# The diagonals of B in a selective scan: filled through DRAM instead of multiplied on GpSimd

### What is the reference?

```python
A = -jnp.exp(A_log)
delta = jax.nn.softplus(x @ W_d1.T @ W_d2.T + b_d2)
Bt = x @ W_Bm.T
Ct = x @ W_Cm.T
def step(h, inp):
    x_t, d_t, b_t, c_t = inp
    h = jnp.exp(d_t[:, :, None] * A) * h + (d_t * x_t)[:, :, None] * b_t[:, None, :]
    y = jnp.einsum('ben,bn->be', h, c_t)
    return (h, y)
```

### Which lines change?

GpSimd builds no diagonals any more. For each batch and each half of the partitions DRAM holds a region in which one diagonal is a line of constant stride. At the head of the program, after the weight loads, the regions are filled with zeros (8 transfers, 1 MB each). When the values of a pair of batches stand in `bT`, SyncE writes them in 16-byte pieces (4 states) to their places, 1024 pieces per transfer, waits until the first four transfers are done, and reads 2 MB per batch back into `M`. The matmuls wait for that transfer instead of for GpSimd. `M` now lives through both stages, and the split weights of the first stage lie in its second buffer. The comb and its load are gone.

```diff
@@ attention, sync, after the weight loads
+            diag.zero(eng, dram["zeros"])
@@ scan_inputs
-        w_high, w_low = ({name: sb(f"{name}_{n}", [P, KD, EI], F32R) for name in ("m_in", "m_skip")} for n in ("high", "low"))
+        room = keep.M[:, 1, :, :, :].rearrange("p q k f -> p (q k f)").rearrange("p (a b k e) -> p a b k e", a=2, b=2, k=KD)
+        w_high, w_low = ({name: room[:, a, n, :, :] for n, name in enumerate(("m_in", "m_skip"))} for a in range(2))
@@ scan_inputs, sync
                 if i == 0:
                     for m in range(2):
                         keep.load_c(eng, m)
+                    eng.wait_ge(keep.diag.zeroed, 16 * 2 * B)
+                bt_r.now(eng, i, 1)
+                for b in range(2 * i, 2 * i + 2):
+                    keep.diag.write(eng, b, keep.bT)
+                if i == 0:
+                    eng.wait_ge(keep.diag.written, 16 * 4)
+                    keep.load_m(eng, 0)
+                    sk_ps.now(eng, 1, 3)
+                    keep.load_m(eng, 1)
@@ new
+class Diagonals:
+    def __init__(self, nc):
+        self.dram = nc.dram_tensor("diag_scratch", (B, 2, TB * (ROW + NS // NQ)), F32, kind="Internal").ap()
+        self.zeroed = nc.alloc_semaphore("m_diag_zeroed")
+        self.written = nc.alloc_semaphore("m_diag_written")
+    def region(self, b, g):
+        return self.dram[b:b + 1, g:g + 1, :].rearrange("a c f -> (a c f)")
+    def zero(self, eng, zeros):
+        for b in range(B):
+            for g in range(2):
+                eng.dma_start(self.region(b, g).rearrange("(t f) -> t f", t=TB),
+                              zeros.to_broadcast((TB, ROW + NS // NQ))).then_inc(self.zeroed, 16)
+    def write(self, eng, b, bT):
+        n = NS // NQ
+        for g in range(2):
+            places = self.region(b, g).rearrange("(t f) -> t f", t=TB)[:, 0:ROW].rearrange("t (c s) -> t c s", c=NQ * NBLK)
+            eng.dma_start(places[:, :, 0:n], bT[g * TB:(g + 1) * TB, b, :, :, :].rearrange("p q k n -> p (q k) n"))\
+               .then_inc(self.written, 16)
@@ Keep
+    def load_m(self, eng, b):
+        for g in range(2):
+            rows = self.diag.region(b, g)[0:TB * ROW].rearrange("(t f) -> t f", f=ROW)
+            eng.dma_start(self.M[g * TB:(g + 1) * TB, b % 2, :, :, :].rearrange("p q k f -> p (q k f)").bitcast(F32), rows)\
+               .then_inc(self.m_in[b % 2], 16)
@@ scan, sync
-            eng.dma_start(comb[:, :], dram["comb"]).then_inc(comb_in, 16)
             keep.load_c(eng, 2)
+            eng.wait_ge(keep.diag.written, 16 * 2 * B)
             for m in range(3, 2 * B):
                 b, half = (m - 3) // 2, (m - 3) % 2
+                if half and b + 2 < B:
+                    eng.wait_ge(u_r, (b + 1) * KE * NQ)
+                    keep.load_m(eng, b + 2)
@@ scan, gpsimd
-            eng.wait_ge(comb_in, 16)
-            diagonals(0, 0)
             product(2)
-            diagonals(0, 1)
             product(3)
...
-                if b + 1 < B and j % 8 in (2, 4):
-                    diagonals(b + 1, j % 8 // 2 - 1)
@@ scan, tensor, inputs(k)
-                if e == 0 and q % 2 == 0:
-                    eng.wait_ge(m_r, 2 * b + q // 2 + 1)
+                if e == 0 and q == 0:
+                    eng.wait_ge(keep.m_in[b % 2], 32 * (b // 2 + 1))
```

More of the change, by code:

```diff
@@ L48 @@
 NQ = 4
+ROW = S * NS
 @contextmanager
@@ L317, in load_weights, with attention @@
         eng.dma_start(tile[(slice(None),) * len(tile.shape)], dram[name]).then_inc(sem, 16)
-def attention(nc, nm, w, split, dram):
+def attention(nc, nm, w, split, dram, diag):
     with ExitStack() as ctx:
@@ L1442, in _, with __init__ @@
                     delta(i, e)
+class Diagonals:
[16 more added lines that the diff above has]
+               .then_inc(self.written, 16)
 class Keep:
-    def __init__(self, ctx, nc, w):
+    def __init__(self, ctx, nc, w, diag):
+        self.diag = diag
         sb, _ = buffers(ctx, nc)
@@ L1459, in __init__ @@
         self.c_in = [nc.alloc_semaphore(f"m_c_in{i}") for i in range(3)]
+        self.M = sb("m_b_diag", [P, 2, NQ, NBLK, TB * n], F32R)
+        self.m_in = [nc.alloc_semaphore(f"m_diag_in{i}") for i in range(2)]
         self.c_dram = nc.dram_tensor("c_scratch", (NS, T), F32, kind="Internal").ap()
@@ L1483, in scan @@
         hb = sb("m_h", [P, NB, NN, S])
-        M = sb("m_b_diag", [P, 2, NQ, NBLK, TB * NN], F32R)
+        M = keep.M
         ST = sb("m_dxT", [P, KE, NBLK, 2, P], F32R)
-        comb = sb("m_comb", [P, TB])
         room = nm.XN[:, :, :, :].rearrange("p b h f -> p (b h f)")
@@ L1497, in scan @@
         sem = lambda n: nm.sems.new(n)
-        dec_r, u_r, h_r, p_r, y_r, m_r = (sem(f"m_{n}_r") for n in ("decay", "u", "h", "p", "y", "diag"))
+        dec_r, u_r, h_r, p_r, y_r = (sem(f"m_{n}_r") for n in ("decay", "u", "h", "p", "y"))
         dx_r, twice_r, high_r, low_r, tp_r = (sem(f"m_{n}") for n in ("dx_r", "dx_twice", "dxT_high", "dxT_low", "dxT_ps_r"))
-        yT_r, o_r, x_r, comb_in = (sem(f"m_{n}") for n in ("yT_r", "o_r", "x_r", "comb_in"))
+        yT_r, o_r, x_r = (sem(f"m_{n}") for n in ("yT_r", "o_r", "x_r"))
         part_r, whole_r, swapped = (sem(f"m_{n}") for n in ("y_part_r", "y_whole_r", "y_swap_r"))
@@ L1758, in _, with selective_scan @@
                 out_product(B - 1, h, LAST_O[h], range(KE - 1, KE))
-def selective_scan(nc, nm, w, dram):
+def selective_scan(nc, nm, w, dram, diag):
     with ExitStack() as ctx:
-        keep = Keep(ctx, nc, w)
+        keep = Keep(ctx, nc, w, diag)
         scan_inputs(nc, nm, w, dram, keep)
@@ L2151, in build @@
         late = weights(ctx, nc, LATE)
+        diag = Diagonals(nc)
         with ExitStack() as parts:
@@ L2157, in build @@
                 w = weights(first, nc, EARLY) | late
-                attention(nc, nm, w, split, dram)
+                attention(nc, nm, w, split, dram, diag)
                 nm.sems.next_phase()
@@ L2166, in build @@
         for phase in PHASES[:max(upto - 3, 0)]:
-            phase(nc, nm, late, dram, *([out] if phase is experts else []))
+            phase(nc, nm, late, dram, *([out] if phase is experts else [diag] if phase is selective_scan else []))
             nm.sems.next_phase()
@@ L2186, in layout @@
     out = {
-        "comb": (np.arange(P)[:, None] % TB == np.arange(TB)[None, :]).astype(np.float32),
+        "zeros": np.zeros((1, ROW + NS // NQ), np.float32),
         "part_masks": np.where(low_rows, -1, 0).astype(np.float32),
```

### Where does the old version spend its time?

The page is one execution under the profiler, slowest core; times in us unless marked ns, Lnnn a source line. Parts: engine busy times, 40 slices in busy tenths (PEclk is TensorE's granted clock), DMA queues, the critical chain, the costliest instruction groups (busy, mean ns, idle before and its releaser), DMA issues. The chain is left out here.

```text
span 857.0 us, 14762 instructions
## 1 busy us (share of the span) xinstructions
PE 731.5 (85%) x5216; PEld 583.6 (68%) x5216; DVE 529.1 (62%) x1045; ACT 426.5 (50%) x870; POOL 358.0 (42%) x208
## 2 busy tenths in 40 slices
PE   5889997544999398748999989977799999999997
PEld 4677775543788374235676767755678888888886
DVE  5655564766678577359799989936444434444443
ACT  3535443774443365778576767533433333334331
POOL 2510030311053402059999999831043444333333
PEclk9989999776999779869899999999799999999999
DMA  9200000000000001320040402001164334343421
GB/s 335 96 1 2 2 2 2 1 1 0 1 1 1 2 0 24 78 52 1 19 81 2 99 1 51 1 1 56 38 160 118 101 113 119 95 128 90 124 67 49
DMA packets 21394, 45.28 MB, mean 53 GB/s; under 512 B 2459, under 2 KB 11931, under 8 KB 20700
## 3 DMA queue, kind: packets, MB, share of 16 engines
q1 hardware_dynamic: 21340, 44.56, 18.4%
HBM read 43.31 MB, written 1.25 MB: 52 GB/s over the span
## 5 line engine op out<-in xcount | busy, mean ns | idle before, releaser
L1644 DVE TENSOR_TENSOR_SCAN m_h<-m_decay,m_u 128x256 f32<-128x256 f32 x256 | 152.2, 665 | 11.7 <-PE m_u L1693 6.7
L1968 POOL TENSOR_TENSOR e_act<-e_gated,e_share_rows 128x512 f32<-128x512 f32 x56 | 91.1, 1628 | 160.5 <-DVE e_gated L2133 136.4
L1541 ACT ACTIVATE m_decay<-m_deltaT,m_A 128x256 f32<-128x256 f32 x256 | 107.9, 497 | 12.9 <-DVE m_h L1644 12.6
L1609 POOL TENSOR_TENSOR m_h<-m_h,m_C 128x2048 f32<-128x2048 f32 x24 | 109.3, 4574 | 8.9 <-DVE m_h L1644 8.8
L2133 DVE TENSOR_TENSOR e_gated<-e_silu,e_up 128x512 f32<-128x512 f32 x56 | 38.4, 687 | 103.2 <-ACT e_silu L2070 80.8
L1693 PE MATMUL m_u<-m_b_diag,m_dxT 128*128 128x256 f32 x512 | 82.3, 306 | 4.0 <-DVE m_h L1644 4.0
L2070 ACT ACTIVATE e_silu<-e_gate 128x512 f32<-128x512 f32 x56 | 33.4, 598 | 97.4 <-PE e_gate L251 97.4
L1693 PEld LDWEIGHTS m_u<-m_b_diag,m_dxT 128*128 128x128 f32 x512 | 69.4, 198 | 16.5 <-issue 8.5
L1718 PE MATMUL m_y<-m_h,identity 64*64 64x256 f32 x512 | 70.2, 395 | 9.9 <-POOL m_h L1609 9.9
L1718 PE MATMUL m_y_crossed<-m_h,identity 64*64 64x256 f32 x512 | 70.1, 395 | 0.0
L251 PE MATMUL e_out<-e_weights_high,e_act_high 128*128 128x256 f32 x224 | 63.4, 283 | 2.5 <-DVE e_act_low L2123 2.5
(11 more groups left out here) (344 smaller groups left out, 1969.9 us busy)
## 6 DMA issues: line engine op xcount, KB each, us to landing
e_weights<-in_experts SPq DMA_DIRECT2D x28, 384.0 KB, 4.3
m_C<-c_scratch SPq DMA_DIRECT2D x6, 1024.0 KB, 9.3
e_share_rows<-share_scratch SPq DMA_DIRECT2D x24, 256.0 KB, 4.1
e_share_rows<-share_scratch SPq DMA_DIRECT2D x16, 384.0 KB, 3.9
m_wide<-c_scratch SPq DMA_DIRECT2D x2, 1024.0 KB, 8.5
e_share_rows<-share_scratch SPq DMA_DIRECT2D x16, 128.0 KB, 3.4
X<-in_x SPq DMA_DIRECT2D x4, 256.0 KB, 5.5
fsT<-in_fsT SPq DMA_DIRECT2D x1, 1024.0 KB, 7.9
```

The source lines that it names most:

```text
L1541: a = eng.activation(dec[:, k % ND, n, :], keep.delta[:, e, b * S:(b + 1) * S], ACT.Exp, scale=keep.A[:, s:s + 1])
L1609: eng.tensor_tensor(hb[:, at_h, :, :], hb[:, at_h, :, :], keep.C[m % 3], ALU.mult).then_inc(p_r, 1)
L1644: h = eng.tensor_tensor_scan(hb[:, k % NB, n, :], dec[:, k % ND, n, :], inputs[:, n, :], 0.0, ALU.mult, ALU.add)
L1968: eng.tensor_tensor(AC[:, h, :], GU[:, h, :], CB[:, r, h * HALF:(h + 1) * HALF], ALU.mult).then_inc(ac_r.sem, 1)
```

### How fast was the old version?

| what | us |
|---|---|
| median of three runs | 856.83 |
| the profiled execution, its own time | 858.84 |
| span of that profile | 857.0 |
| TensorE matmul busy in the span | 731.5 (85%) |
| VectorE busy | 529.1 (62%) |
| ScalarE busy | 426.5 (50%) |
| GpSimd busy | 358.0 (42%) |
| scans `m_h` on VectorE, 256 of them | 152.2 |
| C products on GpSimd, 24 of 32 | 109.3 |
| inputs `m_u` on TensorE, 512 matmuls | 82.3 |

### Faster or slower?

New time over old: 1.0097, so slower.

The changed kernel takes 867.54 us (median of four runs, 862.03 to 871.29), the kernel before 858.59 us beside it. The ratio is 1.0097 with a 95% interval of 1.0066 to 1.0128: slower by 1%, clear of the noise. The profiled execution took 862.03 us (span 860.2), the fastest of the four, against a span of 857.0 before. Its first half ran ahead of the kernel before: at 300 to 305 us TensorE's granted clock was 1.00 of 2.4 GHz, before it was 0.50, the 1.2 GHz level, and the last write of `bT`, the tile that holds the values of B, came at 361.14 instead of 367.05. Over the profiles of all six kernels that write ended between 361.46 and 367.37 us (361.46 here, 367.37 before), so the lead is not put down to the change, and stretches inside the trace say more here than the two spans.

The account below looks back on a forecast made before the run. GpSimd was taken to pace the recurrence while building diagonals, with VectorE the close next limit. From 856.8 us, minus 4.5 for its relief, plus 4 for M arriving late, came 856.3; predicted 856, between 848 and 868.

Parts of the forecast that it names:

- the other copies find the queue nearly idle: In the transfer queue: the other copies, and 8 MB of zeros after the head, were taken to find it nearly idle.
- M, expected 4 us late: At the recurrence's start: M at 373 to 383, 0 to 6 us late for the first m_u, likely 4.
- the size of the gain: In the recurrence: 29 us less GpSimd work, 0.8 to 2.6 us back per batch in three batches; 4.5 us, 2 to 8.
- No change, 856 us, 848 to 868: Whole kernel: 856 us predicted, with chances 0.32 faster, 0.36 within half a per cent, 0.32 slower.
- VectorE's 94%: In the recurrence: VectorE's 41.51 us would fill 44.2 us at the last stretch's 94%, or 42.4 at 98%.
- Removing the diagonals brings nothing at the start: Before the first m_u at 377.07: it waits over 3 us after the first diagonals, on the transposed delta x.
- Both prices: Ahead of the recurrence: 4096 pieces at 60 to 100 ns, 15 to 25 us; 2 MB back at 426 GB/s, 7 us.
- Slower if a piece costs 150 ns, with 19 us of delay: Partial DRAM writes at 150 ns a piece: pieces take 38 us, M near 396, 19 us late, time about 871.

### Why was the prediction wrong?

**The main cause of the slower time** is a pause of 19.3 us, 18.5 more than before, at the end of the stage ahead of the recurrence. SyncE issues the transfers of this part through one queue. It put the 4 MB of reads of M (the matrix with B's values on diagonals) in ahead of a 32 KB store that it waits for, and ahead of four transfers of 16-byte pieces; the stage ends for all engines only when SyncE is through. The store took 20.2 us. With the same transfers, but neither the store nor the last pieces behind the reads, the pause was 0.8 us and the kernel took 846.62 us instead of 867.54. Against the pause stood a recurrence 10.4 us shorter, 167.2 us from first to last scan instead of 177.6.

**The step that failed** and turned the result is the sentence that the other copies find the queue nearly idle: it put the wait behind the reads at nothing. It also looked at the wrong wait: M, expected 4 us late, held nothing up. The second step that failed is the size of the gain, taken as 4.5 us and measured as 10.4.

**Point by point:**

- *"No change, 856 us, 848 to 868."* Measured 867.54 us, 1.0% slower. The range held it, at its very edge; the direction did not. That it was held is luck: the cost at the start was too low by 14.5 us (4 against 18.5) and the gain by 5.9 us (4.5 against 10.4), and the two errors cancelled in part.
- *The gain in the recurrence, 4.5 us from 2 to 8.* It was 10.4 us, with the six in-loop diagonal products alone left out of the kernel before as well as in the changed kernel. That GpSimd sets the pace and that its relief shortens the recurrence was right, the size was not. The sum took VectorE's 94% in the last stretch as what it may reach without diagonals, with 98% as the other bound. GpSimd was still busy 44.32 of 47.00 us in that stretch, so it was not free of the old limit. Relieved, VectorE was busy 44.27 and 43.71 of 45.00 us, 97 to 98%. Its wait for m_u, TensorE's products with M, in the scans was 6.3 us over 380 to 557 before and fell to 1.0. But 98% gives only 2.6 us for a batch. From the starts of scans 1, 65, 129, 193 and 256, the four batches took 44.5, 45.3, 46.1 and 41.7 us before and 40.1, 42.9, 43.2 and 41.0 after: 2.4 and 2.9 us in the second and third, 4.4 in the first, 0.7 in the last.
- *Removing the diagonals brings nothing at the start.* Right. From the stage's end to the first m_u were 8.9 us before and 8.8 in the kernel whose pause is gone.
- *M's contents come 4 us late.* This was the wrong thing to wait for. No matmul waited for M in any of the four kernels that read it from DRAM: from the recurrence's first product to the first m_u they all took 8.8 us. Both prices were off, in opposite directions. The first 4096 pieces, issued from 346.24 on, had all landed at 354.57, 8.3 us and not 15 to 25. The reads went at about 185 GB/s (4.19 MB from 354.57 to 377.3), not at the 426 GB/s of the weight loads.
- *"The other copies find the queue nearly idle."* For the 8 MB of zeros it holds: they ran behind the weight loads, and the kernel with all of them took 846.62 us. For C's second store and the last pieces it was wrong: they were issued right behind 4 MB, and the stage's end hung on them. It could be read off SyncE's program: reads of M, then the store, then the wait for it, then the pieces.
- *Slower if a piece costs 150 ns, with 19 us of delay.* The delay was of that size, but from the order in the queue, not from the price of a piece (32 ns at most). That the two numbers agree is chance.

**A term that the sum did not have is the clock.** In the first batch of the kernel before, TensorE waited 2.01 and 1.76 us for GpSimd's products, and each time its granted clock fell soon after from 1.00 to the 1.2 GHz level. The rows of the first time, by the timelines of TensorE and VectorE (start, duration, idle before) and by windows (busy us of TensorE, its weight loads, VectorE, ScalarE and GpSimd, then clock, DMA share, GB/s):

```profile
407.39 0.43 PE L1718 MATMUL m_y<-m_h,identity 64*64 64x256 f32 x2 [2.01 <-POOL m_h L1609]
...
408.62 2.07 PE L1693 MATMUL m_u<-m_b_diag,m_dxT 128*128 128x256 f32 x8
```

```profile
410.79 2.42 DVE L1644 TENSOR_TENSOR_SCAN m_h<-m_decay,m_u 128x256 f32<-128x256 f32 x4 [1.52 <-PE m_u L1693]
```

```profile
408.00:412.00 4.00, 4.00 (x36) 2.51 (x28) 2.48 (x6) 0.11 (x1) 4.00 (x2) 0.57 0.02 4
```

Eight products m_u took 2.07 us where the trace has 1.20 at a clock of 1.00. VectorE waited 1.52 us for them here and 1.79 us the second time (granted clock 0.50 at 422 to 424 us), together 3.3 of the first batch's 4.4 us. In the changed kernel the clock was 1.00 from 400 to 557 us, and without the in-loop diagonals from 400 to 545. This is read from one profile of each kernel and was not tried by itself. Freeing GpSimd doesn't rule such a fall out: with the reads moved behind the store the clock fell to 0.62 and 0.70 at 400 to 410 us, and the recurrence took 168.6 us.

The Trainium skill, page "DMA: Bandwidth & Descriptors", section "Queues, rings and completion order", says that each DMA engine consumes a ring's descriptors in their order. The trace agrees: 20.2 us for a 32 KB store behind 4 MB, 3.1 us for the same store ahead of them, and 11.5 us with 2 MB ahead. The Trainium skill, page "Perfetto Trace Analysis", section "DMA Instruction — HWDGE (DVE, Sync)", has the issue last until its descriptors are generated, with engines starting on them early when there are more than the buffer holds. The issue times fit this: four piece transfers took 2.76 us to issue with the reads drained and 14.53 us with the reads in the queue.

What stays open: the changed kernel and the one with the reads behind the store and the last pieces in the recurrence differ by 20.9 us in their medians, and the pause explains 18.5; the rest is within the spread of the runs (862.03 to 871.29 and 842.68 to 847.48). From 360 to 372 us the reads kept all 16 DMA engines busy (share 1.00 and 1.03), and no run put the store into another queue, so whether a second queue would have let it past is not shown; what the runs show is that moving it, and the pieces, takes the pause away. Why the reads of M reach only 185 GB/s was not tried; each fills 64 partitions, the weight loads fill 128.

### What carries over to other kernels?

Before pricing a new transfer by when its data is needed, list what the issuing engine has to get through the same queue after it, and what waits for that engine: a small store, or only the issue of many small pieces, behind megabytes of prefetch can hold a stage's end that the prefetch itself has nothing to do with. Put waits and small transfers ahead of bulk reads, or move them past the stage's end (here 867.54 to 846.62 us with the same bytes). And take the speed of the next limiting engine from a stretch in which the first limit is really gone; a stretch where the old limiter is still 94% busy understates it. Look, too, at what TensorE's granted clock does after its waits on the old limiter.

### What was not expected of the hardware?

- Issuing is not free while reads are in the queue: four transfers of 1024 pieces each took SyncE 2.76 us with the reads done, 14.53 us behind 4 MB of them, and 17.64 us behind those and a 1 MB load of C.
- Pieces of 16 bytes were cheap: 4096 of them landed within 8.3 us of the first issue, 8.3 x 16 / 4096 = 32 ns each per engine at most, against 97 ns for a 1 KB packet of the C loads (12.4 us x 16 / 2048).
- Reads of 1 MB in rows of 16 KB from DRAM ran at about 185 GB/s from the first issue to SyncE's going on, and at 210 to 216 while the DMA engines were busy throughout, half of the 426 GB/s of the weight loads at the program's head.
